# Key and query stacks of 50 rows in a wider type, two heads in the row halves of TensorE, exponentials of 1024 columns

### What is the reference?

```python
def _L1_xattn_ref(query, key_value, Wq, bq, Wk, bk, Wv, bv, Wo, bo):   # 16 heads of 16 channels
    Q = query @ Wq.T + bq            # B=4, S=256
    K = key_value @ Wk.T + bk        # T=1601
    V = key_value @ Wv.T + bv
    # Q, K, V split into heads: B, H, S or T, 16
    scores = jnp.einsum('bhsd,bhtd->bhst', Q, K) * scale
    attn = jax.nn.softmax(scores, axis=-1)
    ctx = jnp.einsum('bhst,bhtd->bhsd', attn, V)
    return ctx.reshape(B, S, D_MODEL) @ Wo.T + bo
```

### What was edited?

Keys and queries are split into two parts of the type float32r (a 32-bit type of TensorE) instead of three bf16 parts. The stack has three terms of 16 rows and two rows for the maximum: 50 rows instead of 99. Two heads are stacked in the partitions 0 to 49 and 64 to 113, so that the score matmuls and the maximum matmuls of a pair of heads use one row half of the array each, and write to different banks. Scores are computed every second step, four matmuls for two heads and two context tiles, into one area of two banks; one exponential reads both banks (1024 columns). The next scores wait for that exponential; before, they waited for the exponential before the last. Maximum matmuls come in pairs. The maximum rows are transposed in f32 into bank 0 and split by VectorE into two parts; four DMAs place them instead of three. One split step of the keys goes on ScalarE and one on GpSimd. The DRAM copies hold two 4-byte parts instead of three 2-byte parts. The feed-forward's hidden tiles share memory with two tiles of the fast-weight block.

```diff
-    PARTS = 3
-
-    TERMS = 6
-    STACK = TERMS * HD
+    PARTS = 2
+
+    STACK = 3 * HD
     DEEP = STACK + PARTS
+    SIDES, SIDE = 2, 64
...
-        bank = [psum(f"c_bank{n}") for n in range(8)]
+        bank = [psum(f"c_bank{n}") for n in range(2)]
+        score_banks = psum("c_score", SIDES)
+        bank += [score_banks[:, n * 512:(n + 1) * 512] for n in range(SIDES)]
+        bank += [psum(f"c_bank{n}") for n in range(4, 8)]
...
-        k_stack = sb("k_stack", [P, 2, GROUP, CTX], BF16)
-        q_stack = sb("q_stack", [P, HEADS, SEQ], BF16)
+        k_stack = sb("k_stack", [P, 2, GROUP // SIDES, CTX_EVEN], F32R)
+        q_stack = sb("q_stack", [P, HEADS // SIDES, SEQ], F32R)
...
-        gu = sb("gu", [P, IT, SEQ])
+        gu_pair = [t[:].rearrange("p (a b) -> p a b", a=2) for t in (f_h, f_spare, sb("gu_last", [P, 2 * SEQ]))]
...
+        def max_unit(u):
+            c, rest = divmod(u, 2 * GROUP)
+            pair, j, side = rest // 4, rest // 2 % 2, rest % 2
+            return c, pair, j, side
+
+        def side_rows(side, rows_):
+            return slice(SIDE * side, SIDE * side + rows_)
...
 # SyncE
                 def stack_max(i, g):
                     sp.wait_ge(*max_row_ready(i, g + 1))
                     for n in range(PARTS):
-                        sp.dma_start(q_stack[STACK + n:STACK + n + 1, g * GROUP:(g + 1) * GROUP, :],
-                                     max_row[n * GROUP:(n + 1) * GROUP, :]).then_inc(max_stacked.sem, 16)
+                        for side in range(SIDES):
+                            row = SIDE * side + STACK + n
+                            sp.dma_start(q_stack[row:row + 1, g * 2:(g + 1) * 2, :].bitcast(F32),
+                                         max_row[side * 2:(side + 1) * 2, n, :].bitcast(F32)).then_inc(max_stacked.sem, 16)
...
 # ScalarE
+                def exponentials(i, g, t, first):
+                    n, b, pair = g * SCORES + t // SIDES, t // 4, t // 2 % 2
+                    act.wait_ge(*score_psum(i, n + 1))
+                    if not first or g * PAIRS + b >= 2:
+                        act.wait_ge(*tiles_added(i, g * PAIRS + b - 1))
+                    if t < STEPS - SIDES:
+                        act.activation(probs[:, (g * PAIRS + b) % 2, pair * 2:(pair + 1) * 2].rearrange("p h t s -> p (h t s)"),
+                                       score_banks[:], ACT.Exp).then_inc(prob_ready.sem, 1)
...
-                            act.wait_ge(*score_psum(i, n + 1))
...
-                                act.activation(probs[:, (g * PAIRS + b) % 2, t % 4].rearrange("p t s -> p (t s)"), score_bank(g, t)[:],
-                                               ACT.Exp).then_inc(prob_ready.sem, 1)
...
+                            if t % SIDES == 0:
+                                exponentials(i, g, t, first)
...
 # VectorE
-                    step(dve.tensor_reduce(neg_max[:], chunk_max[:], AX.X, ALU.max, negate=True), 1)
-                    view = neg_max[:].rearrange("p (h j) -> p j h", j=TOK)
-                    step(dve.tensor_copy(max_part[:, :, 0, :], view), 2)
-                    step(dve.tensor_tensor(view, view, max_part[:, :, 0, :], ALU.subtract), 3)
-                    step(dve.tensor_copy(max_part[:, :, 1, :], view), 4)
-                    dve.tensor_tensor(max_part[:, :, 2, :], view, max_part[:, :, 1, :], ALU.subtract).then_inc(max_part_ready.sem, 1)
+                    dve.tensor_reduce(neg_max[:], chunk_max[:], AX.X, ALU.max, negate=True).then_inc(max_part_ready.sem, 1)
...
-                    dve.tensor_copy(max_row[:], rows_bank(g)[0:PARTS * GROUP, 0:SEQ]).then_inc(max_row_ready.sem, 1)
+                    dve.tensor_copy(max_row[:, 0, :], bank[0][0:GROUP, 0:SEQ]).then_inc(max_step.sem, 1)
+                    dve.wait_ge(*max_step(i, g + 1))
+                    dve.tensor_tensor(max_row[:, 1, :], bank[0][0:GROUP, 0:SEQ], max_row[:, 0, :].bitcast(F32),
+                                      ALU.subtract).then_inc(max_row_ready.sem, 1)
...
 # TensorE
                 def max_scores(i, g, units, first=False):
...
-                        if n >= 3:
-                            pe.wait_ge(*max_read(i, n - 2))
...
-                        pe.matmul(bank[MAX_BANKS[n % 3]][:, 0:width(c)], q_stack[0:STACK, g * GROUP + h, j * P:(j + 1) * P],
-                                  k_stack[0:STACK, g % 2, h, c * CHUNK:c * CHUNK + width(c)], start=True,
+                        if side == 0 and n >= 2:
+                            pe.wait_ge(*max_read(i, n - 1))
...
+                        pe.matmul(bank[MAX_BANKS[n % 3]][:, 0:m], q_stack[side_rows(side, STACK), g * 2 + pair, j * P:(j + 1) * P],
+                                  k_stack[side_rows(side, STACK), g % 2, pair, c * CHUNK:c * CHUNK + m], start=True,
                                   stop=True).then_inc(max_psum.sem, 1)
...
-                        last = pe.matmul(rows_bank(g)[0:PARTS * GROUP, j * P:(j + 1) * P],
-                                         max_part[:, j].rearrange("p n h -> p (n h)"), ident_b[:], start=True, stop=True)
+                        last = pe.transpose(bank[0][0:GROUP, j * P:(j + 1) * P], neg_max[:, j * GROUP:(j + 1) * GROUP], ident[:])
...
                 def scores(i, g, t, first):
-                    n = g * STEPS + t
+                    n = g * SCORES + t // SIDES
...
-                    elif n >= 2 or not first:
-                        pe.wait_ge(*prob_ready(i, n - 1))
-                    for e in range(2):
-                        h, tile = (t % 4, t // 4 * 2 + e) if t < STEPS - 2 else (t % 2 * 2 + e, CTILES - 1)
...
-                        last = pe.matmul(score_bank(g, t)[0:m, e * SEQ:(e + 1) * SEQ], k_stack[0:DEEP, g % 2, h, tile * P:tile * P + m],
-                                         q_stack[0:DEEP, g * GROUP + h, :], start=True, stop=True)
+                    if n >= 1 or not first:
+                        pe.wait_ge(*prob_ready(i, n))
+                    for x in range(2):
+                        pair, tile = (t // 2 % 2, t // 4 * 2 + x) if t < STEPS - SIDES else (x, CTILES - 1)
...
+                        for side in range(SIDES):
+                            at = side * 512 + x * SEQ
+                            last = pe.matmul(score_banks[0:m, at:at + SEQ], k_stack[side_rows(side, DEEP), g % 2, pair, tile * P:tile * P + m],
+                                             q_stack[side_rows(side, DEEP), g * 2 + pair, :], start=True, stop=True)
                     last.then_inc(score_psum.sem, 1)
...
-                            if t == ROWS_STEP + 2 and (g < GROUPS - 1 or more):
-                                pe.wait_ge(*max_row_ready(ni, ng + 1))
-                            scores(i, g, t, first)
+                            if t % SIDES == 0:
+                                scores(i, g, t, first)
```

More of the change, by code:

```diff
@@ L1375, in fast_weights_softmax_and_lut @@
         ctx_in = sig("c_ctx_in", 16)
-        k_psum, k_full_ready, k_rest_ready, k_part1_ready, k_parts_ready = (sig("c_" + n, 2 * CHUNKS) for n in (
-            "k_psum", "k_full_ready", "k_rest_ready", "k_part1_ready", "k_parts_ready"))
+        k_psum, k_full_ready, k_parts_ready = (sig("c_" + n, 2 * CHUNKS) for n in ("k_psum", "k_full_ready", "k_parts_ready"))
         k_written = [sig(f"k_written{n}", 16 * 2 * CHUNKS // K_SLOTS) for n in range(K_SLOTS)]
@@ L1387, in fast_weights_softmax_and_lut @@
         s_in_ready, fq_squares, fq_ready, fh_ready, fo_ready, x4_ready, q_parts_ready = stages("fast_dve", 7)
-        q_written, q_stacked = sig("q_written", 32), [sig(f"q_stacked{g}", 16 * TERMS) for g in range(GROUPS)]
-        k_stacked = [[sig(f"k_stacked{n}{half}", 2 * 16 * TERMS) for half in "ab"] for n in range(2)]
+        q_written, q_stacked = sig("q_written", 32), [sig(f"q_stacked{g}", 96) for g in range(GROUPS)]
+        k_stacked = [[sig(f"k_stacked{n}{half}", 2 * 96) for half in "ab"] for n in range(2)]
         MAXES = 2 * GROUP * CHUNKS
@@ L1496, in _ @@
                 for n in range(2):
-                    for h in range(GROUP):
-                        sp.dma_start(k_stack[STACK:DEEP, n, h], ones_row[:]).then_inc(ones_in.sem, 16)
+                    for pair in range(GROUP // SIDES):
+                        for side in range(SIDES):
+                            sp.dma_start(k_stack[SIDE * side + STACK:SIDE * side + DEEP, n, pair, 0:CTX].bitcast(F32), ones_row.bitcast(F32)).then_inc(ones_in.sem, 16)
                 sp.sem_inc(stored.sem, 16)
@@ L1504, in write_k @@
                     sp.dma_start(k_dram[i, :, a * P:(a + 1) * P, c * CHUNK:c * CHUNK + width(c)].rearrange("n p s -> p n s"),
-                                 k_part[:, u % K_SLOTS, :, 0:width(c)]).then_inc(k_written[u % K_SLOTS].sem, 16)
+                                 k_part[:, u % K_SLOTS, :, 0:width(c)].bitcast(F32)).then_inc(k_written[u % K_SLOTS].sem, 16)
                 def stack_k(i, g, half):
                     c0, c1 = ((0, HALF), (HALF, CTX))[half]
```

(43 more changed lines are left out.)

86 lines of the change are left out of this document (30 added, 56 removed).

### Where does the old version spend its time?

The page is one execution under the profiler, slowest core; times in us unless marked ns, Lnnn a source line. Parts: engine busy times, 40 slices in busy tenths (PEclk is TensorE's granted clock), DMA queues, the critical chain, the costliest instruction groups (busy, mean ns, idle before and its releaser), DMA issues.

```text
span 1402.5 us, 20408 instructions
## 1 busy us (share of the span) xinstructions
PE 1161.2 (83%) x7136; PEld 750.6 (54%) x7136; DVE 816.3 (58%) x1724; ACT 593.1 (42%) x1123; POOL 267.0 (19%) x245
## 2 busy tenths in 40 slices
PE   3789898956989999994748879887898879988886
PEld 2355555534868888884422435353554435543355
DVE  2745545434567777775338755766575756666622
ACT  2232424212365555552312445644543436445530
POOL 3300010002445555532500022001300013000000
PEclk9899999975899999997776899999999999999998
DMA  9010100002111111102261243322323233223000
GB/s 310 1 47 1 47 1 1 1 0 69 46 46 46 46 46 46 39 27 63 69 99 55 36 76 92 86 43 39 90 52 91 36 64 80 50 74 59 14 8 7
DMA packets 63787, 73.71 MB, mean 53 GB/s; under 512 B 12265, under 2 KB 50346, under 8 KB 63682
## 3 DMA queue, kind: packets, MB, share of 16 engines
q1 hardware_dynamic: 60962, 68.09, 19.4%
q10 hardware_dynamic: 2720, 4.26, 0.8%
HBM read 59.69 MB, written 12.46 MB: 51 GB/s over the span
## 4 chain that ended last, share of the span: by engine, by line
PE 22%; issue 12%; DVE 11%; DMA 3%; SPq 3%; ACT 1%; POOL 1%; DVEq 0%; POOLq 0%; ACTq 0%
DVE chunk_max L1911 6%; PE c_bank L2185 4%; PE c_bank L2171 3%; PE c_bank L2147 3%; PE c_bank L1996 3%; PE c_bank L2079 3%; PE c_bank L2091 2%; DMA q_stack<-max_row 1%; PE c_bank L2129 1%; SPq L1514 1%; DMA q_parts<-q_part 1%; PE c_bank L2102 1%; DMA c_ctxT<-in_ctxT 1%; DVE c_den L1938 1%; PE c_bank L2038 1%
## 5 line engine op out<-in xcount | busy, mean ns | idle before, releaser
L1741 ACT ACTIVATE probs<-c_bank 128x512 f32<-128x512 f32 x384 | 224.4, 599 | 300.6 <-PE c_bank L2171 298.0
L1911 DVE TENSOR_REDUCE chunk_max<-c_bank 128x1 f32<-128x512 f32 (+1 forms) x512 | 264.3, 566 | 147.3 <-PE c_bank L2147 145.4
L2147 PE MATMUL c_bank<-k_stack,q_stack 96*128 96x512 bf16 (+1 forms) x512 | 173.3, 366 | 43.2 <-DVE chunk_max L1911 21.9
L2171 PE MATMUL c_bank<-q_stack,k_stack 99*128 99x256 bf16 (+1 forms) x832 | 160.8, 284 | 34.8 <-DMA q_stack<-max_row 22.3
L2171 PEld LDWEIGHTS c_bank<-q_stack,k_stack 99*128 99x128 bf16 (+1 forms) x832 | 74.3, 102 | 123.9 <-issue 41.2
L2185 PE MATMUL c_bank<-probs,c_v 128*32 128x256 f32 (+1 forms) x1664 | 120.0, 405 | 3.2 <-ACT c_den L1730 1.9
L2147 PEld LDWEIGHTS c_bank<-k_stack,q_stack 96*128 96x128 bf16 x512 | 51.9, 102 | 113.6 <-DVE chunk_max L1911 72.5
L949 PE MATMUL b_bank<-lnT_hi,w_hi 128*128 128x512 f32 x256 | 105.1, 410 | 7.4 <-DVE h_full L1183 6.7
L950 PE MATMUL b_bank<-lnT_lo,w_hi 128*128 128x512 f32 x256 | 102.9, 402 | 0.0
L951 PE MATMUL b_bank<-lnT_hi,w_lo 128*128 128x512 f32 x256 | 102.7, 401 | 0.0
L1000 POOL TENSOR_TENSOR h_lo<-h_full,h_hi 128x512 fp32r<-128x512 f32 x64 | 85.8, 1341 | 68.4 <-ACT h_hi L1047 68.4
(11 more groups left out here) (277 smaller groups left out, 2163.8 us busy)
## 6 DMA issues: line engine op xcount, KB each, us to landing
k_stack<-k_parts SPq DMA_DIRECT2D x96, 128.0 KB, 4.5
k_parts<-k_part SPq DMA_DIRECT2D x24, 384.0 KB, 3.0
c_ctxT<-in_ctxT SPq DMA_DIRECT2D x5, 1601.0 KB, 6.9
k_stack<-k_parts SPq DMA_DIRECT2D x96, 72.1 KB, 2.7
landing<-in_gateT SPq DMA_DIRECT2D x8, 512.0 KB, 3.9
landing<-in_upT SPq DMA_DIRECT2D x8, 512.0 KB, 4.8
landing<-in_downT SPq DMA_DIRECT2D x8, 512.0 KB, 5.7
a_ctxT<-in_ctxT SPq DMA_DIRECT2D x2, 1601.0 KB, 9.6
```

The costliest lines, as they stand in the source:

```text
L1741: act.activation(probs[:, (g * PAIRS + b) % 2, t % 4].rearrange("p t s -> p (t s)"), score_bank(g, t)[:], ACT.Exp).then_inc(prob_ready.sem, 1)
L1911: dve.tensor_reduce(chunk_max[:, u % (2 * GROUP), c:c + 1], bank[MAX_BANKS[n % 3]][:, 0:width(c)], AX.X, ALU.max).then_inc(max_read.sem, 1)
L2147: pe.matmul(bank[MAX_BANKS[n % 3]][:, 0:width(c)], q_stack[0:STACK, g * GROUP + h, j * P:(j + 1) * P], k_stack[0:STACK, g % 2, h, c * CHUN ...
L2171: last = pe.matmul(score_bank(g, t)[0:m, e * SEQ:(e + 1) * SEQ], k_stack[0:DEEP, g % 2, h, tile * P:tile * P + m], q_stack[0:DEEP, g * GRO ...
```

### How fast was the old version?

| what | value |
|---|---|
| median of 3 runs | 1402.14 us (1401.04 to 1402.93) |
| the profiled execution | 1404.26 us, span 1402.5 us |
| TensorE matmul busy | 1161.2 us (83%) |
| TensorE weight load busy | 750.6 us (54%) |
| VectorE busy | 816.3 us (58%) |
| ScalarE busy | 593.1 us (42%) |
| GpSimd busy | 267.0 us (19%) |
| TensorE in 1000 to 1100, 1200 to 1300 us | 91.37, 86.63 us busy, granted clock 0.97, 0.97 |
| VectorE in the same stretches | 64.95, 64.60 us busy |
| ScalarE in the same stretches | 48.10, 49.41 us busy |

### What was predicted before the run?

TensorE was taken to bound the last stage; halving score and maximum starts would remove 5.2 us per group, 83 us over 16 groups, of which about 38 us were kept after switches and waits, giving 1364 us, between 1330 and 1408.

### Faster or slower?

The edit cost 8.1% of the run time.

The changed kernel takes 1514.32 us (median of 4 runs, 1510.7 to 1526.69) against 1401.59 us: a ratio of 1.0805, interval 1.0754 to 1.0856. The prediction was 1364 us; the time went the other way. Ratios leave out the executions that were over 1.5% above the fastest of their kernel: one of those with the pair's wait undone on the halves (1521.43 us) and one of those with alternating banks beside the pairs (1494.55 us).

What follows compares the result with a forecast made beforehand.

Steps and rivals of the forecast that it cites:

- The two halves run side by side and the wider type costs almost the same.: Last stage's score and maximum matmuls: paired row halves need half the starts; 512 columns of the wider type pitch at 0.23 us.
- 83 us of starts are saved, and changes between halves and whole array cost perhaps 1.5 us a group.: Last stage on TensorE: starts fall from 5.7 + 5.5 to 3.0 + 3.0 us per group; switching costs perhaps 1.5 us.
- About 38 of the 83 us stay.: Whole last stage: of 83 us saved over 16 groups, about 38 us kept after switching costs and waits.
- the 5.2 us that the sum saved: Score and maximum matmuls of one group of four heads: 5.2 us removed by halving the starts, 83 us over 16 groups.
- VectorE will bound the groups with few projections.: Two groups per batch in the last stage: VectorE keeps 24 maxima of 682 ns and eight short ones, so it bounds them.
- The wait for the maximum rows stays or grows.: Last stage: this wait, 14.1 us in 400 us, remains or grows because the steps that cover it get shorter.
- One exponential of about 1.05 us empties both score banks and the next scores wait for it.: Last stage's scores: one exponential, estimated at 1.05 us from 599 ns for half; next scores wait where little other work lies between.
- The strongest way to a slower kernel is that the halves run one after the other.: Row-half matmuls in the last stage run serially, with type, switch and score-buffer costs: about 1450 us; slower was given 0.17.

### Why was the prediction wrong?

**The main cause.** TensorE lost its clock. In the last stage the granted clock fell from 0.94 to 0.76: 363 us at 1.2 GHz instead of 82 us, and the stage became 117 us longer. TensorE was busy for 289 us of this time instead of 71 us. If all work takes twice as long there, the 218 us more cost 109 us; this is an estimate, and an upper one, since a pair of maxima took 0.80 us at 1.2 GHz and 0.39 to 0.50 us at 2.4 GHz. Beside this TensorE stood idle 56 us longer, 154.5 instead of 98.7 us; the work that the row halves save went the other way, by up to 48 us to make the sum 117 us. The Trainium skill has a rule for it in TensorE: Matmul & The Clock Gate, Terms: the penalty is about the throttled time, times one less the share of the clock. For 281 us more this gives 140 us, an estimate by that page; it counts idle time too, and the trace shows at most 109 us.

That the clock is enough by itself is shown by the changed kernel with its maxima issued and waited for one at a time, as before, at 1488 us: there TensorE stood idle 94 us of the last stage, no longer than before, and the stage was still 96 us longer, with 366 us at 1.2 GHz.

**What lowered the clock** was found by undoing parts. Two parts do it, each by itself, the row halves and the pairs of maxima; a third, the one score area, costs time too:

| rows of a matmul | maxima | score banks | time, us | clock in the last stage | us at 1.2 GHz | changes of mode |
|---|---|---|---|---|---|---|
| halves | pairs | one area (the change) | 1514 | 0.76 | 363 | 469 |
| halves | one at a time | one area | 1488 | 0.76 | 366 | 500 |
| whole array | pairs | one area | 1511 | 0.84 | 247 | 224 |
| whole array | pairs | alternating | 1476 | 0.84 | 234 | 224 |
| whole array | one at a time | one area | 1445 | 0.91 | 132 | 224 |
| whole array | one at a time | alternating | 1423 | 0.89 | 150 | 224 |
| whole array (before, bf16) | one at a time | alternating | 1402 | 0.94 | 82 | 224 |

The time is the median, the clock that of the profiled execution; with alternating banks after the change that was the longest one (1495 and 1435 us). With one score area on the whole array the pairs cost 66 us; with single maxima the halves cost 43 us; the one score area costs 35 us beside the pairs and 22 us beside single maxima, where alternating banks cut TensorE's idle time from 106 to 86 us and not the time at 1.2 GHz. Pairs and halves together cost 69 us, not 109. Beside the pairs the halves change three things that cancel out: TensorE's busy time fell from 640 to 615 us although 289 instead of 211 us of it ran at 1.2 GHz, and its idle time rose from 122.4 to 154.5 us.

That the clock follows how TensorE is fed, and not the other way alone, is shown by issuing every score and maximum matmul twice: the time at 1.2 GHz fell by about 107 us, and about 95 us of additional work cost 57 us (one execution). It is not the waits for VectorE alone: with the halves, undoing only the pair's wait took that wait from 55.5 to 25.1 us in 500 us and the time only from 1514 to 1505 us. Why matmuls in row halves keep the clock down is not shown.

Point by point:

- *The two halves run side by side and the wider type costs almost the same.* Right for the halves: two maximum matmuls of 512 columns fill 0.39 us, as one did. The wider type costs a little more than was thought: on the whole array matmuls of 512 columns follow at 0.237 us instead of 0.220 us (medians), and weight loads take 398 to 434 us of the last stage instead of 307 us.
- *83 us of starts are saved, and changes between halves and whole array cost perhaps 1.5 us a group.* The starts are saved, but the cost was mis-sized: a change costs about 0.2 us at the full clock and there are 245 more of them, an estimated 49 us over 16 groups or 3.1 us a group, twice the term. A visit of four scores between whole-array matmuls takes about 0.44 us and costs its neighbours 0.2 us more, against 0.44 us for four before.
- *About 38 of the 83 us stay.* This is the step that failed. The sum priced every stretch at the clock of before, with no term for the clock at all, and took the time saved on TensorE as a gain; the clock cost up to 109 us, longer idle time 56 us. In a group where the clock stayed nearly full one sees what the sum should have given (before, then after; length, busy time of TensorE, weight loads, VectorE, ScalarE, GpSimd, clock, DMA):

```profile
1021.50:1063.00 41.50, 38.10 (x271) 23.70 (x269) 26.93 (x59) 19.54 (x33) 0.89 (x2) 1.00 0.23 40
```
```profile
1062.10:1106.50 44.40, 37.71 (x269) 23.14 (x267) 26.91 (x55) 18.00 (x20) 0.89 (x2) 0.96 0.17 33
```

  The group is 2.9 us longer. Against the 5.2 us that the sum saved stand 16 more changes (30 instead of 14), an estimated 3.2 us, longer waits, 3.4 us (6.7 instead of 3.3 us, for the maxima above all), and 3.4 us at half clock, up to 1.7 us. So even here nothing was left. In a group with little other work (before, then after) the clock takes over:

```profile
1268.20:1296.30 28.10, 23.12 (x192) 10.42 (x192) 19.62 (x41) 15.19 (x28) 0.00 (x0) 0.94 0.25 45
```
```profile
1342.70:1385.10 42.40, 31.13 (x194) 14.82 (x192) 19.79 (x37) 13.93 (x15) 0.00 (x0) 0.50 0.16 30
```

  The same steps take 42.4 instead of 28.1 us, all of them at 1.2 GHz: TensorE is busy 8.0 us longer and idle 6.3 us longer, with VectorE's work unchanged.
- *VectorE will bound the groups with few projections.* Wrong in kind: VectorE's work stayed at 390 us while the stage grew, and in the group just shown VectorE was busy for 19.8 of 42.4 us. A pair of maxima waits until one of three banks is left unread, so TensorE and VectorE wait for each other in turn: VectorE's idle time before its maxima rose from 70.5 us in 400 us to 106.0 us in 500 us, TensorE's wait for the maxima from 14.2 to 55.5 us.
- *The wait for the maximum rows stays or grows.* Right: 14.1 us in 400 us, then 20.2 us in 500 us, a little more per us.
- *One exponential of about 1.05 us empties both score banks and the next scores wait for it.* Right in mechanism: it takes 1.023 us, TensorE's wait for exponentials went from 4.8 us in 400 us to 15.4 us in 500 us, and on the whole array alternating banks gave back 35 us beside the pairs (1511 to 1476 us) and 22 us beside single maxima (1445 to 1423 us).
- *The strongest way to a slower kernel is that the halves run one after the other.* They don't; the slower side came through the clock, which no sentence named, although the trace before shows that it can fall: 0.71 in 700 to 740 us, where TensorE is busy for 20.1 of 40 us, and 0.93 in 900 to 1000 us.

Left open: why row halves keep the clock down; why the wider type and the rest still cost 1.0 to 1.75% (the longer weight loads are one candidate, not tried alone); how the halves do with alternating banks, which was not run; and what starts the stage 11 us earlier (the key split has one step less on ScalarE and one less on GpSimd; this was not tried alone).

### What carries over to other kernels?

Where TensorE is the bound and its clock can fall, time saved on TensorE is not yet time saved: ask what the clock will be in the thinner stretches, and look at the granted clock of each stage before and after. Row halves did not pay here, where two or four matmuls of that shape stand between matmuls of the whole array; count the changes of shape and price each (0.2 us here). Whether they pay where many of them follow each other was not tried. Work handed over two by two through three banks made the two engines wait in turn (14.2 us in 400 us became 55.5 us in 500 us).

### What was not expected of the hardware?

- A change between tile shapes costs about 0.2 us at the full clock: about half of it before the first matmul of the new shape (0.309 instead of 0.216 us from start to start), and half behind it, as the new weights aren't loaded ahead (a load at 1104.66 with its matmul, against one at 1213.23 for a matmul at 1213.38).
- The busy share alone didn't tell where the clock would fall. In 880 to 887 us both kernels ran at 2.4 GHz with TensorE busy for 5.48 us (before) and 5.59 us (after) of 7 us; the clock of the kernel before stayed up until 931.5 us, that of the changed kernel fell at 887.0 us for 51.2 us (before, then after):

```profile
880.00:887.00 7.00, 5.48 (x48) 2.06 (x37) 6.15 (x9) 3.15 (x6) 0.00 (x0) 1.00 0.00 0
```
```profile
880.00:887.00 7.00, 5.59 (x50) 2.56 (x42) 4.75 (x10) 4.16 (x4) 0.00 (x0) 1.00 0.35 92
```

- What the halves changed was less how often the clock fell than how long it stayed down: with single maxima and one score area it fell 17 times in the last stage with the halves and 18 times on the whole array, but for up to 61.4 us instead of 17.1 us.
- Issuing the same matmuls twice cost 57 us for about 95 us of work: the clock of the last stage rose from 0.76 to 0.84, and TensorE's idle time fell from 154.5 to 137.7 us.
